# A graph network's second node layernorm computed inside the second edge layer instead of the last stage

## The chip, the cores and the metric

The kernel runs on one core of one Trainium2 chip. The metric is device time in microseconds (us) of one execution; lower is better. Engines are named as in the profile: PE is TensorE, DVE is VectorE, ACT is ScalarE, POOL is GpSimd, SP is SyncE (here it only issues transfers).

## The reference, cut to what matters

There are 50000 nodes with 128 features each, and 50000 edges. `gather` and `segment_sum` go by the edges' end points.

```python
h = maximum(layernorm(x), 0)
# layer 1: a degree-normalized graph convolution
deg = segment_sum(1, src);  dis = where(deg > 0, deg ** -0.5, 0)
w   = where(src == dst, 0, dis[src] * edge_weight * dis[dst])
x   = x + segment_sum(w * h[dst], src) + dis * dis * h
h = maximum(layernorm(x), 0)
# layer 2: edge filters, then an MLP on the nodes
filter = silu(edge_attr @ We1 + be1) @ We2 + be2
agg = segment_sum(h[src] * filter, dst)
out = x + h + (silu(agg @ Wn1 + bn1) @ Wn2 + bn2)
```

In the last line, `h` is the second layernorm of the node's own row. It is wanted twice: gathered by edges for the messages, and once for every node in the output.

## The kernel before

Nodes and edges are handled in groups of K = 10 tiles of 128 rows: 39 full groups and a tail of 80 rows. Each group has 5 pairs of tiles. The program is written engine by engine, with semaphores by hand. Five stages follow each other, with a barrier of all engines between them:

- **Stage 0** counts degrees with one-hot matmuls (DVE builds the one-hots) and makes constants. POOL splits the two biases b2e and b2n into bf16 terms, then waits for DVE's first row statistics and computes layernorm scales (`nodes_1.coefficients`).
- **Nodes 1** computes the first layernorm of all rows and writes two DRAM tables: `g_table` (what edges gather) and `z_table` (the row's running sum, scaled by its degree term, with the degree in a further column).
- **Edge layer 1** (`edge_layer(1)`): POOL gathers rows of `g_table` by edge (L657, an indirect transfer for each tile), PE sums rows with an equal key inside a tile, POOL adds the sums into `z_table` (L683, an indirect transfer that accumulates).
- **Edge layer 2** (`edge_layer(2)`, `mlp` is true): gathers rows of `z_table` by edge, normalizes the gathered rows (DVE `norm`, ACT `norm` to `normed`), makes filters on PE and ACT, multiplies (`send`, tile `message`), sums on PE, copies the sums on ACT (`sums`, L833), and POOL adds them into `m_table`.
- **Last stage**: the nodes' own second layernorm and the MLP. `LayernormNodes` `nodes_2` loads rows of `z_table` (`rows_n`), DVE takes statistics (L198), POOL computes coefficients, ACT normalizes 8 tiles of a group (L205) and POOL 2 tiles; PE transposes the aggregated rows `mn` (L1101), multiplies by Wn1 (L1108), adds the bias b2n by a matmul of first rows with bf16 terms (L1120), multiplies by Wn2 (L1124); DVE adds the result (L1033) and the scaled row (L1018); SP stores `out`. `on` is the ring of output rows, 8 groups deep.

In an edge layer POOL's program for each pair is, in this order: two gathers for the group after next; a wait until every earlier accumulating transfer has landed (`sums_added`); a wait for the pair's sums (`sums_ready`); two accumulating transfers. In the layer's tail, when no gathers are left, the pair is only the wait and the two transfers.

SP's program for a group of edge layer 2 is five `spread` loads (128 KB each, the keys laid across partitions; each waits for POOL and for DVE's comparisons), then five `ea` loads (50 KB each, waiting for PE). After the last group SP loads the first 8 groups of `z_table` rows for `nodes_2`, while POOL is still working off its last pairs.

DVE's program for group g of edge layer 2 goes over five pairs k: `send(g, k)`, `compare(g + 1, k)`, and after k = 2 `norm(g + 1)`, which waits until all ten gathers of group g + 1 have landed. ACT normalizes group g + 1 after k = 3.

In the last stage PE runs, for each pair p, `turn(p + 2)`, `hide(p + 1)`, the bias matmul and the two tiles' product with Wn2 for p. DVE statistics run six groups ahead (`AHEAD[2]`), loads eight.

Of the kernel before, what the change touches and what calls it, by code (L numbers as in the profile page):

```python
# [16 lines left out]
ALU = mybir.AluOpType  # L17
ACT = mybir.ActivationFunctionType
# [5 lines left out]
N = 50000  # L24
# [3 lines left out]
Q = 32  # L28
# [8 lines left out]
ACT_TILES = 8  # L37
AHEAD = {1: 4, 2: 6}
# [6 lines left out]
assert ACT_TILES == K - 2 and RING % 2 == 0 and NG % 2 == 1 and 2 < NG % RING < RING  # L45
assert max(AHEAD.values()) <= RING - 2
# [26 lines left out]
def build(nc, x, src, dst, src_by_tile, dst_by_tile, attr_t, edge_weight, we1, be1, we2, be2, wn1, bn1, wn2, bn2, out):  # L73
    main = P * T
    with ExitStack() as ctx:
# [27 lines left out]
        b2e, b2n = sb("b2e", [3 * Q, D]), sb("b2n", [3 * Q, D])  # L103
        b2e_terms, b2n_terms = sb("b2e_terms", [3 * Q, 2 * D], BF16), sb("b2n_terms", [3 * Q, 2 * D], BF16)
# [160 lines left out]
        with ExitStack() as ph:  # L265
# [24 lines left out]

            @block.sync
            def _(sp):
# [8 lines left out]
                for held, b in ((b2e, be2), (b2n, bn2)):  # L301
                    sp.dma_start(held[:, :], b.partition_broadcast(3 * Q)).then_inc(weights_in, 16)
# [13 lines left out]
            def _(pool):  # L316
# [21 lines left out]
                for b2, terms in ((b2e, b2e_terms), (b2n, b2n_terms)):  # L338
                    pool_steps.link(nc.gpsimd.tensor_copy(rest[:, :], b2[:, :]))
                    for quadrant in range(3):  # L340
                        pool_steps.link(nc.gpsimd.tensor_copy(terms[:, 0:D], rest[:, :]))
                        for at in range(quadrant + 1, 3):
                            later = slice(at * Q, (at + 1) * Q)
                            pool_steps.link(nc.gpsimd.tensor_copy(term[later, :], terms[later, 0:D]))
                            pool_steps.link(nc.gpsimd.tensor_tensor(rest[later, :], rest[later, :], term[later, :],
                                                                    ALU.subtract))
                    pool_steps.link(nc.gpsimd.tensor_copy(terms[:, D:2 * D], terms[:, 0:D]))
# [179 lines left out]
        def edge_layer(layer):  # L527
# [6 lines left out]
            with ExitStack() as ph:  # L534
# [33 lines left out]
                if mlp:  # L568
# [4 lines left out]
                    st, small, coef = buf("st", [P, K, 6]), buf("small", [P, 4, K]), buf("coef", [P, 2, 2, K])  # L573
                    eps_d = buf("eps_d", [P, K])
# [15 lines left out]
                def groups(eng, group, per_turn=None):  # L590

                    with eng.Fori(0, NG // 2 - 1) as i:
# [22 lines left out]
                def _(sp):  # L615
                    def group(g, i, b, tiles, n):
# [17 lines left out]
                        if mlp:  # L634
# [529 lines left out]
```

## Time and profile before

| what | value |
|---|---|
| time, median of 3 runs | 3232.0 us (3231.45 to 3232.93) |
| profiled execution: its span, from the first to the last instruction | 3241.6 us |
| POOL busy | 2412.7 us (74%) |
| DVE busy | 1434.2 us (44%) |
| PE busy | 1292.9 us (40%) |
| ACT busy | 888.2 us (27%) |
| mean DMA rate | 107 GB/s |

Of the profiled execution no time other than its span is given; it stands for that execution's own time. It is 9.6 us (0.3%) above the median. Busy times are sums over stages with different limits, so the rows further down are taken stage by stage. In the profile a name such as `rows_n<-z_table` is what an instruction writes and what it reads. `SPq` and `POOLq` are an engine's sequencer.

### The profile page before, as it was taken

The numbers are of one execution on the slowest core, as the hardware profiler recorded it, in microseconds if no ns is written. First come the engines' busy times: TensorE is split into PE (matmuls) and PEld (weight loads), VectorE is DVE, ScalarE is ACT, GpSimd is POOL, SyncE is SP. The second block draws the span as 40 slices with busy tenths as digits, with TensorE's granted clock in tenths as the row PEclk, the third lists the DMA queues.
The fourth block names the chain that finished last, engine by engine and source line by source line (L and its number), as shares of the span: only waits on it lengthen the run. The fifth ranks groups of instructions, "written<-read, shape, count | busy, mean of one in ns | idle before, by whom it ended". The sixth has DMA issues, their size and how long they took to land. (4 is left out here: it accounts for less than half of the span.)

```text
span 3241.6 us, 36615 instructions
## 1 busy us (share of the span) xinstructions
PE 1292.9 (40%) x5867; PEld 1005.3 (31%) x5867; DVE 1434.2 (44%) x6645; ACT 888.2 (27%) x2208; POOL 2412.7 (74%) x2658
## 2 busy tenths in 40 slices
PE   5300222222222222222144545353645454554899
PEld 3200122222222222222123434242433343333777
DVE  9999412121212121212134444444444343436888
ACT  7677100000000000000012212122222222224999
POOL 2255688888888888888758888888888888865786
PEclk9755555555555555555555655556556555556999
DMA  2199544444444444444334444444444444445885
GB/s 78 34 395 387 165 83 80 83 80 83 80 83 82 82 82 81 83 81 83 39 70 66 72 65 72 66 71 67 71 67 68 69 70 68 68 111 155 275 284 190
DMA packets 270215, 347.69 MB, mean 107 GB/s; under 512 B 41332, under 2 KB 227672, under 8 KB 270168
## 3 DMA queue, kind: packets, MB, share of 16 engines
q0 software_dynamic: 137600, 104.17, 24.6%
q1 hardware_dynamic: 132568, 243.06, 23.5%
q14 instruction: 37, 0.30, 0.0%
q8 instruction: 10, 0.16, 0.0%
HBM read 191.72 MB, written 155.34 MB: 107 GB/s over the span
## 5 line engine op out<-in xcount | busy, mean ns | idle before, releaser
L683 POOL DMA_INDIRECT m_table<-sums,sums_at x391 | 629.7, 1610 | 151.5 <-issue 114.6
L683 POOL DMA_INDIRECT z_table<-sums,sums_at x391 | 633.3, 1620 | 141.2 <-issue 113.4
L833 ACT ACTIVATE sums<-pair_sums 128x256 f32<-128x256 f32 x392 | 149.7, 382 | 2052.9 <-PE pair_sums L899 1976.8
L895 PE MATMUL pair_sums<-got,same 128*128 128x128 f32 x392 | 154.6, 498 | 1151.1 <-DMA got<-g_table,gather_at 890.9
L657 POOL DMA_INDIRECT got<-z_table,gather_at x391 | 405.3, 1037 | 130.4 <-issue 110.6
L657 POOL DMA_INDIRECT got<-g_table,gather_at x391 | 389.0, 995 | 119.1 <-issue 119.1
L895 PEld LDWEIGHTS pair_sums<-got,same 128*128 128x128 f32 x392 | 98.3, 311 | 1207.2 <-issue 1127.0
L702 DVE COPY gather_at<-dst_i 128x10 int32 (+2 forms) x40 | 7.2, 183 | 900.1 <-DMA got<-g_table,gather_at 895.1
L895 PE MATMUL pair_sums<-message,same 128*128 128x128 f32 x392 | 120.3, 406 | 634.2 <-DVE message L758 634.2
L726 DVE SCALAR_TENSOR_TENSOR junk<-spread,key,before 128x128 bf16<-128x128 int32 (+2 forms) x782 | 321.2, 411 | 0.0
L895 PEld LDWEIGHTS pair_sums<-message,same 128*128 128x128 f32 x392 | 95.6, 300 | 642.9 <-issue 599.4
L862 PE MATMUL hidden_p<-ea,w1e 50*128 50x256 f32 x392 | 213.6, 642 | 48.8 <-DMA ea<-in_attr_t 48.8
L744 DVE TENSOR_SCALAR eps_d<-got 128x10 f32<-128x10 f32 (+1 forms) x40 | 9.0, 226 | 492.1 <-DMA got<-z_table,gather_at 492.1
L874 PE MATMUL filter_p<-w2e,hidden 128*128 128x128 f32 (+1 forms) x782 | 182.5, 379 | 0.8 <-ACT hidden L822 0.8
L198 DVE BATCH_NORM_STATS2 st_n<-rows_n 128x6 f32<-128x128 f32 (+1 forms) x782 | 169.2, 275 | 23.7 <-DMA rows_n<-z_table 23.6
L205 ACT ACTIVATE gt<-rows_n,coef_n 128x128 f32<-128x128 f32 x391 | 152.4, 479 | 63.6 <-POOL coef_n L142 63.6
L874 PEld LDWEIGHTS filter_p<-w2e,hidden 128*128 128x128 f32 (+1 forms) x782 | 162.5, 289 | 1.6 <-ACT hidden L822 1.6
L724 DVE TENSOR_SCALAR same<-spread,key,weight 128x128 f32<-128x128 int32 (+1 forms) x391 | 151.5, 389 | 25.9 <-DVE key L709 12.3
L813 ACT ACTIVATE normed<-got,coef 128x128 f32<-128x128 f32 x391 | 154.2, 481 | 21.7 <-DVE coef L142 21.7
L758 DVE TENSOR_TENSOR message<-normed,filter_p 128x256 f32<-128x256 f32 x196 | 81.9, 418 | 160.4 <-ACT normed L813 96.9
L205 ACT ACTIVATE on<-rows_n,coef_n 128x128 f32<-128x128 f32 x313 | 144.1, 507 | 15.3 <-DVE coef_n L142 15.2
L721 DVE TENSOR_SCALAR same<-spread,key 128x128 f32<-128x128 int32 (+1 forms) x391 | 131.8, 337 | 7.0 <-DMA spread<-in_dst_by_tile 7.0
(155 smaller groups left out, 3367.2 us busy)
## 6 DMA issues: line engine op xcount, KB each, us to landing
z_table<-zt SPq DMA_DIRECT2D x39, 660.0 KB, 8.6
rows_n<-z_table SPq DMA_DIRECT2D x39, 660.0 KB, 8.3
rows_n<-in_x SPq DMA_DIRECT2D x39, 640.0 KB, 6.6
g_table<-gt SPq DMA_DIRECT2D x39, 640.0 KB, 7.2
spread<-in_src_by_tile SPq DMA_DIRECT2D x195, 128.0 KB
m_table<-zeros SPq DMA_DIRECT2D x195, 128.0 KB
spread<-in_dst_by_tile SPq DMA_DIRECT2D x195, 128.0 KB
mn<-m_table SPq DMA_DIRECT2D x39, 640.0 KB, 6.6
```

What stands on the lines that cost most here:

```text
L198: last = nc.vector.bn_stats(self.st[0:n, b * K + j, :], self.rows[0:n, b, j, 0:D])
L205: last = nc.scalar.activation(to[0:n, b, j, :], self.rows[0:n, b, j, 0:D], ACT.Relu, scale=self.coef[0:n, 0, at:at + 1], bias=self.coef[0: ...
L657: pool.indirect_dma_start(got[0:n, b, j, :], None, table[:, :], bass.IndirectOffsetOnAxis(gather_at[0:n, b, j:j + 1], axis=0)).then_inc(go ...
L683: pool.indirect_dma_start(sums_table[:, :], bass.IndirectOffsetOnAxis(sums_at[0:n, b, j:j + 1], axis=0), sums[0:n, b, j, :], None, compute ...
L721: nc.vector.tensor_scalar(same[0:n, b, k, at:at + others], theirs, mine, None, ALU.is_equal)
L724: nc.vector.tensor_scalar(same[0:n, b, k, at:at + others], theirs, mine, weight[0:n, b, j:j + 1], ALU.is_equal, ALU.mult)
L726: last = nc.vector.scalar_tensor_tensor(out=junk[0:n, (b + k) % 2, at:at + others], in0=theirs, scalar=mine, in1=before[0:n, at:at + other ...
L813: last = nc.scalar.activation(normed[0:n, b, j, :], got[0:n, b, j, 0:D], ACT.Relu, scale=coef[0:n, b, 0, j:j + 1], bias=coef[0:n, b, 1, j: ...
L833: nc.scalar.activation(sums[0:n, b, pair[0]:pair[-1] + 1, 0:D], pair_sums[(b + k) % 2][0:n, 0:len(pair) * D].rearrange("p (j d) -> p j d", ...
L862: nc.tensor.matmul(hidden_p[(b + k) % 2][:, 0:cols], w1e[:, :], ea[:, b, 2 * k * P:2 * k * P + cols], start=True, stop=True).then_inc(hid_ ...
L874: last = nc.tensor.matmul(bank_[0:n, m * D:(m + 1) * D], hidden[:, (b + k) % 2, m * n:(m + 1) * n], w2e[:, :], start=False, stop=(m == len ...
L895: last = nc.tensor.matmul(bank_[0:n, 0:D], same_[:, 0:n], data[0], start=True, stop=(len(pair) == 1))
```

## The change

The nodes' second layernorm moves into edge layer 2. In each group of that layer SP also loads the ten tiles of the nodes' own `z_table` rows (`zr`); DVE takes their statistics with those of the gathered rows, the coefficients are computed for 20 columns instead of 10, ACT normalizes ten more tiles (`un`), and a new DVE step `skip_part` adds the scaled row and the output bias b2n. SP stores the result into `g_table`, which is free by then. At the end of the layer SP loads the first 16 groups of it back (`uo`, ring of DEEP = 16).

The last stage keeps the MLP: PE without the bias matmul, ACT without the layernorm, one DVE addition for each pair into `uo`, POOL idle. SP loads `mn` as before and `uo` 14 groups ahead. Stage 0 loses the bf16 terms of b2n on POOL and gains 38 indirect transfers on POOL (`trial_transfers`) that touch only scratch tables and rows of `x`; nothing reads what they bring. The diff, cut to its core:

```diff
+            def trial_transfers(pool):
+                def put(table, n, c, width, op=None):
+                    how = {"compute_op": op} if op else {}
+                    pool.indirect_dma_start(table, at(n, c), zeros[0:n, 0:width], None, **how).then_inc(trial_done, 16)
+                def get(n, c, m, table, width):
+                    pool.indirect_dma_start(trial_got[0:n, m, 0:width], None, table, at(n, c)).then_inc(trial_done, 16)
+                nc.gpsimd.iota(trial_at[:, :], [[P, 2 * K]], base=0, channel_multiplier=1).then_inc(trial_set, 1)
+                pool.wait_ge(trial_set, 1)
+                for c in range(4):
+                    put(trial_rows[:, :], P, c, D)
...
+                for c in range(4, 7):
+                    put(trial_rows[:, :], P // 2, c, D)
+                for c in range(7, 10):
+                    put(trial_rows[:, :], P - 1, c, D)
+                pool.wait_ge(trial_done, 16 * 18)
+                for c in range(2):
+                    put(trial_rows[:, :], P // 2, c, D, ALU.add)
...
+                for m in range(4):
+                    get(P - 1, m, m, x[:, :], D)
+                pool.wait_ge(trial_done, 16 * 38)
@@ stage 0, POOL
-                for b2, terms in ((b2e, b2e_terms), (b2n, b2n_terms)):
...
+                trial_transfers(pool)
                 for b in range(0, AHEAD[1], 2):
                     nodes_1.coefficients(nc.gpsimd, pool_steps, b, b, b // 2, 2, K, P, "scale")
@@ edge layer 2, SP, between the spread loads and the ea loads of a group
+                            if not isinstance(g, int) or g >= 2:
+                                sp.wait_ge(u_ready, g - 1)
+                                sp.sem_inc(waited, 1)
+                                sp.dma_start(node_rows(g_table, g - 2, K), un[:, b, :, :]).then_inc(u_stored[b], 16)
+                            sp.dma_start(zr[0:n, b, 0:tiles, :], node_rows(z_table[0:N, :], g, tiles)
+                                         ).then_inc(rows_in[b], 16)
@@ edge layer 2, SP, after the last group
-                        for b in range(RING):
-                            nodes_2.load(sp, b, 0, b, K, P)
+                        for g in (NG - 1, NG):
+                            sp.wait_ge(u_ready, g + 1)
+                            n = size(g)[1]
+                            sp.dma_start(node_rows(g_table, g, size(g)[0]), un[0:n, g % 2, 0:size(g)[0], :]
+                                         ).then_inc(u_stored[g % 2], 16)
+                        for b in range(2):
+                            sp.wait_ge(u_stored[b], 16 + 16 * len(range(b, NG + 1, 2)))
+                        for slot in range(DEEP):
+                            sp.dma_start(uo[:, slot, :, :], node_rows(g_table, slot, K)).then_inc(u_in[slot], 16)
@@ edge layer 2, DVE
                     def norm(g, i, b, tiles, n):
+                        both = 2 * tiles
+                        dve.wait_ge(rows_in[b], i * 16 + 16)
+                        for j in range(tiles):
+                            nc.vector.bn_stats(st[0:n, tiles + j, :], zr[0:n, b, j, 0:D])
+                        nc.vector.tensor_copy(eps_d[0:n, tiles:both], eps_d_all[0:n, bass.ds(g * K, tiles)])
+                        nc.vector.tensor_copy(r_now[0:n, b, 0:tiles], r_all[0:n, bass.ds(g * K, tiles)])
                         dve.wait_ge(gathered[b][0], i * 16 * K + 16 * tiles)
...
+                    def skip_part(g, i, b, tiles, n):
+                        dve.wait_ge(u_normed, g + 1)
+                        here = un[0:n, b, 0:tiles, :]
+                        for j in range(tiles):
+                            last = nc.vector.scalar_tensor_tensor(
+                                out=un[0:n, b, j, :], in0=zr[0:n, b, j, 0:D], scalar=r_now[0:n, b, j:j + 1],
+                                in1=un[0:n, b, j, :], op0=ALU.mult, op1=ALU.add)
+                        steps.link(last)
+                        nc.vector.tensor_tensor(here, here, b2n[0:n, :].unsqueeze(1).to_broadcast([n, tiles, D]),
+                                                ALU.add).then_inc(u_ready, 1)
@@ edge layer 2, DVE group, after compare of pair k
+                            if mlp and k == 1:
+                                skip_part(g, i, b, tiles, n)
                             if mlp and nxt and k == 2:
                                 norm(g + 1, i + b, 1 - b, nxt, nxt_n)
@@ edge layer 2, ACT norm, after the ten gathered tiles
                         last.then_inc(normed_ready, 1)
+                        act.wait_ge(u_stored[b], i * 16 + 16)
+                        for j in range(tiles):
+                            at = tiles + j
+                            last = nc.scalar.activation(
+                                un[0:n, b, j, :], zr[0:n, b, j, 0:D], ACT.Relu,
+                                scale=coef[0:n, b, 0, at:at + 1], bias=coef[0:n, b, 1, at:at + 1])
+                        last.then_inc(u_normed, 1)
@@ last stage, SP
+                for g in range(RING):
+                    load(g)
+                for g in range(NG + 1):
+                    tiles, n = size(g)
                     sp.wait_ge(out_ready, g + 1)
+                    if g + RING <= NG:
+                        load(g + RING)
+                    sp.dma_start(node_rows(out, g, tiles), uo[0:n, g % DEEP, 0:tiles, :]).then_inc(rows_out[g % DEEP], 16)
+                    before_, to = g - 2, g - 2 + DEEP
+                    if before_ >= 0 and to <= NG:
+                        tiles, n = size(to)
+                        sp.wait_ge(rows_out[to % DEEP], 16 * (before_ // DEEP + 1))
+                        sp.dma_start(uo[0:n, to % DEEP, 0:tiles, :], node_rows(g_table, to, tiles)
+                                     ).then_inc(u_in[to % DEEP], 16)
@@ last stage, DVE
+                def group(g, i, b, tiles, n):
+                    dve.wait_ge(u_in[b], i * 16 + 16)
+                    for k, js in enumerate(pairs(tiles)):
+                        here = uo[0:n, b, js[0]:js[-1] + 1, :]
+                        dve.wait_ge(branch_summed, g * PAIRS + (k + 3))
+                        last = nc.vector.tensor_tensor(here, out_p[(b + k) % 2][0:n, 0:len(js) * D].rearrange(
+                            "p (j d) -> p j d", d=D), here, ALU.add).then_inc(branch_added, 1)
+                    dve.wait_ge(branch_added, g * PAIRS + (len(pairs(tiles)) + 2))
+                    dve.sem_inc(out_ready, 1)
@@ last stage, PE
                         pe.wait_ge(branch_added, p + 1)
-                        nc.tensor.matmul(bank_[0:n, 0:len(js) * D], first_rows[:, 0:n], b2n_terms[:, 0:len(js) * D],
-                                         start=True, stop=False, skip_group_check=True)
```

Also gone from the last stage: ACT's `norm_turns`, POOL's whole program, DVE's `stage_r`, `add_x1` and statistics, and SP's loads of `z_table`.

## Rows read from the trace of the kernel before

**Rows 1.** Stretches: us; PE, PEld, DVE, ACT, POOL busy; PE clock, DMA share, GB/s.

```profile
1635.00:2953.00 1318.00, 642.85 (x2542) 482.13 (x2542) 586.28 (x3049) 312.75 (x792) 1035.49 (x783) 0.56 0.42 71
2960.00:3241.00 281.00, 252.66 (x1761) 207.68 (x1761) 237.63 (x880) 253.22 (x697) 215.26 (x571) 0.99 0.79 258
```

**Rows 2.** The page's costliest groups: POOL's indirect transfers.

```profile
L683 POOL DMA_INDIRECT m_table<-sums,sums_at x391 | 629.7, 1610 | 151.5 <-issue 114.6
...
L657 POOL DMA_INDIRECT got<-z_table,gather_at x391 | 405.3, 1037 | 130.4 <-issue 110.6
L657 POOL DMA_INDIRECT got<-g_table,gather_at x391 | 389.0, 995 | 119.1 <-issue 119.1
```

**Rows 3.** Waits, edge layer 2, 1700 to 2800 us: total, times, longest.

```profile
DVE eps_d L744 <- DMA got<-z_table,gather_at: 451.6, 34, 15.2
POOL m_table L683 <- issue: 100.5, 327, 1.1
```

**Rows 4.** Timeline of the last stage, PE and DVE: start, duration, instruction.

```profile
2964.32 1.12 PE L1101 MATMUL mt_p<-ident,mn 128*128 128x128 f32 x4 [42.16 <-DMA mn<-m_table]
...
2970.10 0.27 PE L1120 MATMUL out_p<-b2n_terms,first_rows 96*128 96x256 bf16 x1
...
2970.21 0.61 PE L1124 MATMUL out_p<-w2n,hidden 128*128 128x128 f32 x4
...
2973.73 0.27 PE L1120 MATMUL out_p<-b2n_terms,first_rows 96*128 96x256 bf16 x1
...
3238.09 0.35 DVE L1018 SCALAR_TENSOR_TENSOR on<-rows_n,r_now,on 80x128 f32<-80x128 f32 x1
```

**Rows 5.** Waits, last stage, 2960 to 3200 us.

```profile
PEld out_p L1120 <- DVE on L1033: 47.2, 95, 2.4
```

**Rows 6.** Timeline of POOL, stage 0.

```profile
126.40 0.24 POOL L124 TENSOR_TENSOR small_n<-st_n 128x20 f32<-128x20 f32 x1 [103.59 <-DVE st_n L198]
```

**Rows 7.** Timeline of POOL, first pair of edge layer 2.

```profile
1673.35 0.95 POOL L657 DMA_INDIRECT got<-z_table,gather_at  x1 [11.61 <-ACT normed L813]
...
1676.50 1.64 POOL L683 DMA_INDIRECT m_table<-sums,sums_at  x1 [0.94 <-ACT sums L833]
```

**Rows 8.** Groups by form, edge layer 2, 1700 to 2800 us: busy, mean ns.

```profile
L813 ACT ACTIVATE normed<-got,coef 128x128 f32<-128x128 f32 x340 | 134.0, 482 | 0.0
...
L746 DVE BATCH_NORM_STATS2 st<-got 128x6 f32<-128x128 f32 x340 | 68.8, 279 | 0.0
```

**Rows 9.** Groups by form, last stage, 2960 to 3200 us.

```profile
L1018 DVE SCALAR_TENSOR_TENSOR on<-rows_n,r_now,on 128x128 f32<-128x128 f32 x261 | 94.9, 402 | 0.0
```

**Rows 10.** Groups by form, DVE, 0 to 160 us.

```profile
L115 DVE TENSOR_TENSOR q<-q,d_all 128x391 f32<-128x391 f32 x3 | 1.8, 589 | 0.1
```

**Rows 11.** Timeline of DVE, one group's wait for gathers in edge layer 2.

```profile
2818.23 0.17 DVE L744 TENSOR_SCALAR eps_d<-got 128x10 f32<-128x10 f32 x1 [12.74 <-DMA got<-z_table,gather_at]
...
2824.60 0.41 DVE L758 TENSOR_TENSOR message<-normed,filter_p 128x256 f32<-128x256 f32 x1
```

**Rows 12.** Timeline of SP's issues, end of edge layer 2.

```profile
2871.71 4.87 SPq L192 DMA_DIRECT2D rows_n<-z_table  x8
```

**Rows 13.** Timeline of POOL, edge layer 2, one pair and the end.

```profile
2826.17 1.01 POOL L657 DMA_INDIRECT got<-z_table,gather_at  x1 [0.30 <-issue]
...
2830.78 1.59 POOL L683 DMA_INDIRECT m_table<-sums,sums_at  x1 [0.30 <-issue]
...
2874.48 1.63 POOL L683 DMA_INDIRECT m_table<-sums,sums_at  x1 [0.31 <-ACT sums L833]
...
2885.30 1.63 POOL L683 DMA_INDIRECT m_table<-sums,sums_at  x1 [4.69 <-DMA m_table<-sums,sums_at]
...
2951.70 1.44 POOL L683 DMA_INDIRECT m_table<-sums,sums_at  x1 [2.65 <-DMA m_table<-sums,sums_at]
```

**Rows 14.** DMA queues, stage of nodes 1, 162 to 324 us.

```profile
DMA packets 13851, 63.35 MB, mean 391 GB/s; under 512 B 1542, under 2 KB 1622, under 8 KB 13846
```

**Rows 15.** Timeline of DVE, tail group of edge layer 2.

```profile
2920.98 0.16 DVE L740 TENSOR_TENSOR sums_at<-key,detour 80x1 int32<-80x1 f32 x1 [10.14 <-POOLq L677]
```

More of the change, by code:

```diff
@@ L588, in pairs, with groups @@
                     return [range(j, min(j + 2, tiles)) for j in range(0, tiles, 2)]
-                def groups(eng, group, per_turn=None):
-                    with eng.Fori(0, NG // 2 - 1) as i:
+                def groups(eng, group, per_turn=None, first=0):
+                    for g in range(2 * first):
+                        group(g, g // 2, g % 2, K, P)
+                    with eng.Fori(first, NG // 2 - 1) as i:
                         if per_turn is not None:
@@ L791, in _ @@
                         norm(0, 0, 0, K, P)
-                    groups(dve, group, 2 * (3 + (1 + ln_steps if mlp else 0)))
-                    if mlp:
-                        for b in range(AHEAD[2]):
-                            nodes_2.stats(dve, b, 0, b, range(K), P).then_inc(nodes_2.stats_ready, 1)
-                        for b in range(0, AHEAD[2], 2):
-                            nodes_2.coefficients(nc.vector, steps, b, b, b // 2, 2, K, P)
+                    groups(dve, group, 2 * (3 + (2 + ln_steps if mlp else 0)))
                 @block.scalar
@@ L950, in pair_ahead, with deep_groups @@
                 return (g * PAIRS + k, i, b, k, pairs(tiles)[k], n) if k < len(pairs(tiles)) else None
+            def deep_groups(eng, group):
+                with eng.Fori(0, NG // DEEP) as i:
+                    for b in range(DEEP):
+                        group(i * DEEP + b, i, b, K, P)
+                for g in range(NG // DEEP * DEEP, NG + 1):
+                    group(g, g // DEEP, g % DEEP, *size(g))
             @block.sync
             def _(sp):
-                def load(g, i, b, tiles, n):
-                    sp.dma_start(mn[0:n, b, 0:tiles, :], node_rows(m_table[0:N, :], g, tiles)).then_inc(sums_in[b], 16)
@@ L957, in _ @@
-                for b in range(RING):
-                    load(b, 0, b, K, P)
-                    if b == 0:
-                        for spare in range(RING):
-                            sp.dma_start(z_table[N + spare:N + spare + 1, :], zeros[0:1, 0:ZW]
-                                         ).then_inc(rows_out[spare], 16)
-                def group(g, i, b, tiles, n):
-                    sp.wait_ge(out_ready, g + 1)
-                    if to := node_group_ahead(g, i, b, RING):
-                        load(*to)
-                        nodes_2.load(sp, *to)
-                    sp.dma_start(node_rows(out, g, tiles), on[0:n, b, 0:tiles, :]).then_inc(rows_out[b], 16)
```

191 lines of the change are left out of this document (72 added, 119 removed).

## The prediction

> **The bound.** I read the stretches first, then the waits, then the timelines of the two stages that the change touches. Edge layer 2 takes 1318 us, and POOL is busy in 1035 of them, DVE in 586, ACT in 313 [rows 1]. POOL's remaining time is not waiting: a tile costs 1.61 us for the accumulating transfer, 1.04 for the gather, and 0.30 us of issue before each [rows 2], so a group of ten costs 32.5 us, and 39 groups 1266. Before its accumulating transfers it sat idle 327 times for issue alone, 0.31 us on average and never over 1.1, while DVE waited for the gathers 34 times, 13.3 us each [rows 3]. So in this layer work on DVE and ACT is free as long as it stays inside that 13.3 us, and whatever lengthens a POOL group by 1 us costs 39 us.
>
> In the last stage nobody rests: in 281 us PE is busy 253, ACT 253, DVE 238, POOL 215, and the DMA share is 0.79 [rows 1]. Between two bias matmuls three pairs apart lie 3.63 us, so where nothing is late a pair takes 1.21 us on PE. From the first transposition to the last addition lie 273.8 us [rows 4]; over 196 pairs that is 1.40 us each. The difference is waiting, and the largest wait of PE's weight loads there is for DVE's addition [rows 5], whose engine also does statistics and scaled rows.
>
> **Stage 0.** POOL stands idle for 103.6 us before DVE's first statistics arrive [rows 6]. The bf16 terms of b2n go from it, and 38 indirect transfers come in. At the price of the dearest transfer, 1.61 + 0.30 us [rows 2], these are 73 us; five waits for landings at 2.7 us each, the longest uncovered wait of the layer's tail being 2.65 [rows 13], add 13. That is 86 us, and 51 + 13 = 64 at the price of a gather, so I cost them at nothing; the cover is the idle stretch, and all beyond 103.6 us would be paid in full. Nine of the 38 move 127 rows and five 64, shapes that no row shows; that is what the 17 us between are for.
>
> **Layer start.** At the start of edge layer 2 POOL does wait for compute: 11.6 us for the first normalized group and 0.9 for the first sums [rows 7]. DVE now takes ten more statistics before the first coefficients, 10 x 0.279 us, and ACT normalizes ten more tiles before it copies the first sums, 10 x 0.482 us [rows 8]. Together 7.6 at these means; neighbours on one engine overlap a little, so I take 7, with 3 and 9 as bounds.
>
> **Layer, compute.** In edge layer 2 DVE gets, per group, ten scaled rows at 0.402 us [rows 9], one addition over 1280 elements (1.9 us, scaled up from 0.589 us for 391 [rows 10]), ten statistics at 0.279 [rows 8] and two small copies (0.17 each, as the small step in [rows 11]): 9.1 us. All of it lies before the wait for gathers. ACT's ten tiles push back its next filter step, and with it DVE's next `send`, by at most 4.8 us. The sum, 13.9, would fill the 13.3; but these means count overlapping neighbours twice (the whole norm, ten statistics and some twenty small steps, took 6.4 us from 2818.23 to 2824.60 [rows 11]), and part of ACT's 4.8 falls where DVE already waits for filters. I cost it at nothing; without the cover each us over is 39.
>
> **Layer, contention.** POOL works beside a busier DVE. A gather takes 0.995 us in layer 1 and 1.037 in layer 2 [rows 2], 0.42 us a group, while DVE has become busier. Some 9 us more of DVE work a group could cost nothing or again 0.5; I take 0.15, so 6 us in all, bounds 0 and 20. What the Trainium skill says on this (SBUF — State Buffer, Who interferes with whom) is that a DVE instruction with two SBUF inputs holds up a GpSimd instruction that reads SBUF, and it infers that descriptor writing is not held up by it; by that the term would be 0 and the sum 6 us lower. No row here separates the two.
>
> **Layer, transfers.** Each group gets a load of 660 KB and a store of 640 KB in one burst behind the fifth `spread` load. At the 391 GB/s that the stage of nodes 1 reached with such blocks [rows 14] the burst lasts 3.4 us. The place where it can hurt is `sums_added`: POOL's pair waits until the accumulating transfers before it have landed. Uncovered, that landing takes up to 2.65 us [rows 13]; covered by two gathers with their issue (2 x 1.34 us) and the next issue it just fits, with some 0.3 us to spare. What a burst can do shows at the layer's end: SP issues 8 loads of `z_table` rows at 2871.71 [rows 12], and the pair of 2874.48 landed so late that the next began only at 2885.30, after 4.69 us of idling instead of 0.30 [rows 13]. That queue was four times as long as a group's, 13.5 us of data. So the bounds are 0 and 4.4 us a group. I take 0.3: the fifth `spread` waits for the comparison behind the first `send` after the norm, so it goes out some 2 us after 2824.60 [rows 11], when POOL begins the pair's gathers (2826.17); the burst then lasts until about the time when the second accumulating transfer (2830.78) starts to move data [rows 13]. What it slows most are gathers, which have 13 us to spare. That is 12 us. The SP waits it adds (`u_ready`) are for a step that DVE finished most of a group earlier; behind them queue the `ea` loads, needed half a group later.
>
> **Layer end.** SP used to load 8 groups behind its last `ea`. Now it first waits for the tail's `skip_part`. DVE is released for the tail group at 2920.98 [rows 15], so the 16 loads of `uo`, 10.5 MB or 27 us at 391 GB/s, start at about 2926 and lie on POOL's last pairs until 2951.70. A pair without cover takes 6.05 us (two times 1.55, one issue, 2.65); in the burst above it took 10.8 (2874.48 to 2885.30) [rows 13]. Two and a half pairs at 4.75 more are 12, less the 4.4 of the old burst: 8 us, bounds 2 and 14.
>
> **Last stage.** PE loses the bias matmul, 0.11 us from its start to the next [rows 4]: a pair comes to 1.10 us, 196 pairs to 216. ACT and DVE lose more than half of their work and no longer set the pace; the rows come from loads issued 8 and 14 groups ahead. With 4 us for filling the pipeline and the last addition, and 4 us of leftover waits, 224 us stand against 273.8: a gain of 50. Its bounds are 54 (no wait left) and 22 (the bias alone, all waits stay).
>
> **Sum**, against the profiled execution's 3241.6 us: 0 + 7 + 6 + 12 + 8 - 50 = -17, or 3224.6. That execution lies 9.6 us above the median of the runs, so the prediction for the median is 3215 us.
>
> **The rivals.** (B) The burst stalls POOL in every group. From 0.74 us of stall a group on (0.3 + 17/39) the change gains nothing. For it speaks the 4.69 us row and the margin of 0.3 us; against it the phase worked out above and that only one pair stalled under a queue four times as long. With 1.5 us a group the time is 3215 + 39 x 1.2 = 3262; with the full 4.4 us it is 3375. The Trainium skill speaks for this one (DMA: Bandwidth & Descriptors, Queues, rings and completion order): each DMA engine takes turns between the queues that have work for it, a packet at a time, so a small transfer beside a bulk one waits behind bulk packets; the trace agrees with 4.69 us.
>
> (C) The last stage loses its bias matmul but its waits stay, because loads and stores of 1.9 MB a group are still what it waits for: gain 22, time 3243. Against it: at 1.10 us a pair the stage needs about 350 GB/s while `uo` loads run, below 391, and 16 groups lie there already.
>
> (D) DVE's chain in edge layer 2 outgrows the gathers: 13.9 against 13.3 at face value is 0.6 us a group, 23 us, time 3238.
>
> (E) The test transfers outlast their idle stretch, for the 127-row shapes: 20 us late gives 3235.
>
> **Chances.** 0.2%, about what a measurement of this kernel tells from no change, is 6.5 us: the band is 3225.5 to 3238.5. My forecast case has 0.70, of which 0.08 lies inside the band (0.3 to 0.7 us more a group); its own range is 3186 to 3232. B has 0.18, all slower; C 0.05, slower; D and E 0.07, of which 0.04 inside the band. Faster 0.62, same 0.12, slower 0.26. The range of 8 in 10 goes from 3190 (almost no stall, contention or late loads) to 3262 (B with 1.5 us).
>
> **Signs.** Right: POOL's stretch from its first gather in edge layer 2 to its last transfer grows by 20 to 40 us; POOL's idle time before accumulating transfers stays mostly 0.30; DVE's wait for gathers shrinks to a few us but does not vanish; POOL's idle stretch in stage 0 is shorter, with DVE's end unmoved; the last stage runs at about 1.10 us a pair with PE's weight loads hardly waiting. Wrong: repeated idling of POOL behind `m_table` transfers (B); PE waiting for `mn` or DVE for `uo` (C); POOL waiting for ACT's sums or for normalized rows throughout (D); DVE's statistics waiting on nothing while POOL is late for them (E).

## The result, and the profile after

The changed kernel takes 3318.6 us (median of 4 runs, 3314.9 to 3326.2) against 3232.5 us for the kernel before: slower by a ratio of 1.0263, 95% interval 1.0248 to 1.0278. The forecast was 3215 us with a range up to 3262. The profiled execution has a span of 3316.4 us, 74.8 more than before. Read in order of time, from one stage's first instruction to the next one's, it comes out as follows:

| stretch | before, us | after, us | difference |
|---|---|---|---|
| start to the first gather of edge layer 1 | 344.1 | 365.8 | +21.7 |
| from there to the first gather of edge layer 2 | 1292.4 | 1288.9 | -3.5 |
| to POOL's first accumulating transfer of the layer | 40.0 | 35.0 | -5.0 |
| from there to its last | 1275.2 | 1387.1 | +111.9 |
| to the end | 289.9 | 239.5 | -50.4 |

The stretches of edge layer 2 and of the last stage, columns as in [rows 1]:

```profile
1654.00:3080.00 1426.00, 728.86 (x2542) 535.52 (x2542) 816.16 (x3819) 456.25 (x1175) 1059.74 (x783) 0.52 0.49 106
3086.00:3316.00 230.00, 218.76 (x1565) 207.24 (x1565) 83.13 (x196) 167.76 (x392) 0.00 (x0) 0.97 0.82 289
```

POOL's busy time in the layer has grown by 24 us only [rows 1], the layer by 107: most of the loss is POOL standing idle. The page's groups of POOL's transfers, the last column again the idle time before them, place it:

```profile
L752 POOL DMA_INDIRECT m_table<-sums,sums_at x391 | 637.8, 1631 | 240.5 <-issue 175.5
...
L726 POOL DMA_INDIRECT got<-z_table,gather_at x391 | 421.5, 1078 | 124.1 <-issue 116.4
```

Against [rows 2] the idle time before accumulating transfers is 89 us more, that before gathers 6 less. The waits from 1700 to 2800 us:

```profile
DVE eps_d L819 <- DMA got<-z_table,gather_at: 201.6, 30, 8.2
POOL m_table L752 <- issue: 145.8, 303, 3.9
DVE gather_at L771 <- issue: 94.5, 15, 6.9
```

DVE still waits 6.7 us a time for the gathers [rows 3], so its longer program sets nothing here. One group in the timeline, SP's issues (SPq) and POOL together, shows the idling:

```profile
2015.69 0.33 SPq L685 DMA_DIRECT2D spread<-in_dst_by_tile  x1
2016.29 0.36 SPq L694 DMA_DIRECT2D g_table<-un  x1
...
2016.85 0.33 SPq L695 DMA_DIRECT2D zr<-z_table  x1
...
2018.05 1.61 POOL L752 DMA_INDIRECT m_table<-sums,sums_at  x1 [0.31 <-issue]
2019.97 1.58 POOL L752 DMA_INDIRECT m_table<-sums,sums_at  x1 [0.30 <-issue]
2021.86 1.01 POOL L726 DMA_INDIRECT got<-z_table,gather_at  x1 [0.30 <-issue]
2023.17 0.98 POOL L726 DMA_INDIRECT got<-z_table,gather_at  x1 [0.30 <-issue]
2026.50 1.71 POOL L752 DMA_INDIRECT m_table<-sums,sums_at  x1 [2.36 <-issue]
```

The third pair of the group begins 2.36 us late where [rows 13] has 0.30, though ACT had copied its sums some 27 us before. The profile gives this wait no releaser here; in the late burst below it names the landing of `m_table` transfers. This is the pattern of the layer: over the 30 groups between 1800 and 2850 us POOL's idle time before the five pairs averages 0.31, 0.31, 2.35, 0.41 and 0.31 us (all five 0.3 before). A group takes 35.5 us instead of 32.65. What the third pair waits for is the landing of the second pair's transfers, those of 2018.05 and 2019.97. The DMA queues in the three microseconds after the first of these (q0 is POOL's queue, q1 SP's; packets, MB, share of 16 engines), and the transfers' landing between 1700 and 2800 us (count, KB, median us from issue):

```profile
q1 hardware_dynamic: 238, 1.03, 96.1%
q0 software_dynamic: 17, 0.03, 3.5%
...
zr<-z_table SPq DMA_DIRECT2D x32, 660.0 KB, 6.9
g_table<-un SPq DMA_DIRECT2D x32, 640.0 KB, 4.3
```

The kernel before in the same three microseconds of a group (2828.84 to 2831.84 us):

```profile
q0 software_dynamic: 198, 0.17, 34.1%
q1 hardware_dynamic: 219, 0.18, 19.6%
```

From 2018 to 2021 us POOL's queue moves next to nothing, although it has gathers and accumulating transfers under way; SP's bulk has the engines. In the trace's packets, on average over the groups, the bulk begins 1.3 us and ends 7.1 us after its first issue.

Stage 0, POOL (first two lines of the test transfers that show the pattern, the last, and what they delay) and DVE's one-hots beside them:

```profile
25.17 2.36 POOL L305 DMA_INDIRECT trial_short<-zeros,trial_at  x1 [0.30 <-issue]
27.83 2.36 POOL L305 DMA_INDIRECT trial_short<-zeros,trial_at  x1 [0.30 <-issue]
...
142.08 2.55 POOL L308 DMA_INDIRECT trial_got<-in_x,trial_at  x1 [0.30 <-issue]
150.20 0.31 POOL L124 TENSOR_TENSOR small_n<-st_n 128x20 f32<-128x20 f32 x1 [5.57 <-DMA trial_got<-in_x,trial_at]
```

```profile
25.46 1.94 DVE L442 TENSOR_SCALAR hot_r<-iota_r,r_now 128x391 bf16<-128x391 f16 x8
...
28.12 1.93 DVE L442 TENSOR_SCALAR hot_r<-iota_r,r_now 128x391 bf16<-128x391 f16 x8
```

The instruction that stood at 126.40 us [rows 6] now starts at 150.20 and waits for the test transfers. Of the 38, 18 take about 2.36 us. The two shown come 2.66 us apart, just the 2.66 us of DVE's turn, and they end 0.13 and 0.14 us after the turn's `hot_r`. The first three (18.60 to 22.44 us) took 1.20, 0.98 and 1.05, though the second of them lay wholly beside `hot_r` as well.

The nine transfers of 127 rows cost most. Three of them on POOL, two turns of `hot_r` beside such transfers, and DVE's first statistics, which came at 122.31 us in the kernel before:

```profile
73.69 4.86 POOL L305 DMA_INDIRECT trial_rows<-zeros,trial_at  x1 [0.30 <-issue]
87.20 5.14 POOL L305 DMA_INDIRECT trial_rows<-zeros,trial_at  x1 [8.65 <-issue]
...
136.38 2.55 POOL L308 DMA_INDIRECT trial_got<-in_x,trial_at  x1 [5.80 <-issue]
```

```profile
74.67 5.10 DVE L442 TENSOR_SCALAR hot_r<-iota_r,r_now 128x391 bf16<-128x391 f16 x8
...
88.49 5.07 DVE L442 TENSOR_SCALAR hot_r<-iota_r,r_now 128x391 bf16<-128x391 f16 x8
...
132.72 7.80 DVE L198 BATCH_NORM_STATS2 st_n<-rows_n 128x6 f32<-128x128 f32 x40
```

The nine take 3.35 us on average, and twice POOL stands idle between two of them where its program has no wait, 8.65 and 5.80 us. With these 13.9 us beyond the usual 0.30 they cost 44 us. All eight one-hot instructions of DVE that took over 1 us (a `hot_r` takes 0.31 in the median) lie beside these nine.

The layer's start, its end and the last stage, to be set beside [rows 7, 12, 13 and 4]:

```profile
1685.21 0.95 POOL L726 DMA_INDIRECT got<-z_table,gather_at  x1 [5.22 <-ACT normed L899]
...
1689.74 1.71 POOL L752 DMA_INDIRECT m_table<-sums,sums_at  x1 [2.33 <-ACT sums L926]
...
3035.03 11.18 SPq L713 DMA_DIRECT2D uo<-g_table  x16
...
3044.34 1.55 POOL L752 DMA_INDIRECT m_table<-sums,sums_at  x1 [7.60 <-DMA m_table<-sums,sums_at]
...
3054.65 1.55 POOL L752 DMA_INDIRECT m_table<-sums,sums_at  x1 [6.91 <-DMA m_table<-sums,sums_at]
...
3064.79 1.55 POOL L752 DMA_INDIRECT m_table<-sums,sums_at  x1 [6.73 <-DMA m_table<-sums,sums_at]
3070.81 1.55 POOL L752 DMA_INDIRECT m_table<-sums,sums_at  x1 [2.61 <-DMA m_table<-sums,sums_at]
...
3089.44 1.12 PE L1123 MATMUL mt_p<-ident,mn 128*128 128x128 f32 x4 [55.80 <-DMA mn<-m_table]
...
3101.85 0.61 PE L1144 MATMUL out_p<-w2n,hidden 128*128 128x128 f32 x4
...
3102.95 0.61 PE L1144 MATMUL out_p<-w2n,hidden 128*128 128x128 f32 x4
...
3311.84 0.29 DVE L1077 TENSOR_TENSOR uo<-out_p,uo 80x128 f32<-80x128 f32 x1 [0.23 <-DVE uo L1077]
```

Three pairs at the layer's end wait for landings beside the 16 loads. In the last stage a pair takes 1.10 us, and from the first transposition to the last addition it takes 222.4 us.

### The profile page after: what moved, and what is told of

The parts are those of the page before. It is cut to its first block and busy times, and to the rows that moved or that the text cites. A ratio compares the mean times of both kernels' runs of the same rounds, so it can differ in the third digit from the quotient of the medians.

```text
span 3316.4 us, 35491 instructions
## 1 busy us (share of the span) xinstructions
PE 1346.8 (41%) x5671; PEld 1057.6 (32%) x5671; DVE 1525.0 (46%) x6734; ACT 946.4 (29%) x2286; POOL 2304.2 (69%) x2115
## 5 line engine op out<-in xcount | busy, mean ns | idle before, releaser
L752 POOL DMA_INDIRECT m_table<-sums,sums_at x391 | 637.8, 1631 | 240.5 <-issue 175.5
L726 POOL DMA_INDIRECT got<-z_table,gather_at x391 | 421.5, 1078 | 124.1 <-issue 116.4
L985 PE MATMUL pair_sums<-message,same 128*128 128x128 f32 x392 | 131.6, 439 | 507.5 <-DVE message L845 507.1
L985 PEld LDWEIGHTS pair_sums<-message,same 128*128 128x128 f32 x392 | 103.3, 323 | 523.0 <-issue 493.1
L964 PE MATMUL filter_p<-w2e,hidden 128*128 128x128 f32 (+1 forms) x782 | 210.2, 423 | 133.4 <-ACT hidden L915 133.4
L952 PE MATMUL hidden_p<-ea,w1e 50*128 50x256 f32 x392 | 233.6, 697 | 50.3 <-DMA ea<-in_attr_t 50.3
L964 PEld LDWEIGHTS filter_p<-w2e,hidden 128*128 128x128 f32 (+1 forms) x782 | 181.6, 321 | 144.2 <-ACT hidden L915 144.1
L1077 DVE TENSOR_TENSOR uo<-out_p,uo 128x256 f32<-128x256 f32 x196 | 83.1, 424 | 195.6 <-PE out_p L1144 195.3
L906 ACT ACTIVATE un<-zr,coef 128x128 f32<-128x128 f32 x391 | 154.1, 480 | 0.0
L952 PEld LDWEIGHTS hidden_p<-ea,w1e 50*128 50x128 f32 x392 | 96.5, 305 | 94.2 <-DMA ea<-in_attr_t 50.7
```

The source lines that it names most:

```text
L726: pool.indirect_dma_start(got[0:n, b, j, :], None, table[:, :], bass.IndirectOffsetOnAxis(gather_at[0:n, b, j:j + 1], axis=0)).then_inc(go ...
L752: pool.indirect_dma_start(sums_table[:, :], bass.IndirectOffsetOnAxis(sums_at[0:n, b, j:j + 1], axis=0), sums[0:n, b, j, :], None, compute ...
L906: last = nc.scalar.activation(un[0:n, b, j, :], zr[0:n, b, j, 0:D], ACT.Relu, scale=coef[0:n, b, 0, at:at + 1], bias=coef[0:n, b, 1, at:at ...
L952: nc.tensor.matmul(hidden_p[(b + k) % 2][:, 0:cols], w1e[:, :], ea[:, b, 2 * k * P:2 * k * P + cols], start=True, stop=True).then_inc(hid_ ...
L964: last = nc.tensor.matmul(bank_[0:n, m * D:(m + 1) * D], hidden[:, (b + k) % 2, m * n:(m + 1) * n], w2e[:, :], start=False, stop=(m == len ...
L985: last = nc.tensor.matmul(bank_[0:n, 0:D], same_[:, 0:n], data[0], start=True, stop=(len(pair) == 1))
```

## The experiments

The theory was that SP's bulk holds up POOL's queue until it is over (rival B), with the test transfers (rival E) as a second loss. Rivals: POOL's group is longer because DVE and ACT are busier; only the amount of the bulk counts and not its place; the size of its packets counts. Before stood at 3232 to 3238 us in every comparison.

**Test transfers alone.**

```diff
-                trial_transfers(pool)
```

> The changed kernel without the 38 test transfers of stage 0; nothing else differs. If they outlast POOL's idle stretch and push everything behind them (rival E of the prediction), the first gather of edge layer 1 comes back from 365.8 us to about 344, and the time falls by 20 to 23 us, to 3296 to 3299. If something else in the changed program makes stage 0 or nodes 1 longer (the later constants, the longer layout), the time stays within 5 us of 3318. Edge layer 2 stays as it is either way: about 35.5 us a group.

3297.2 us, 21.4 less (ratio to before 1.0201, 1.0183 to 1.0218). The first gather of edge layer 1 is back at 342.25 us, from 365.82. This loss is settled, and it is separate.

**Half the bulk.**

```diff
-sp.dma_start(node_rows(g_table, g - 2, K), un[:, b, :, :])
+sp.dma_start(node_rows(g_table, g - 2, K)[0:1, 0:1, :], un[0:1, b, 0:1, :])
```

> The changed kernel, but in the 38 groups of the loop SP stores one row of 512 B instead of the 640 KB of finished rows; the load of 660 KB, all waits and all work of DVE and ACT stay. Left out: the finished rows of these groups don't reach the table, so the last stage adds old rows. Burst theory: what holds POOL's third pair of each group is the bulk on SP's queue, so with half the bytes its idle time falls from 2.35 us to between 0.3 and 1.2 and the time by 1.2 to 2.2 us in each of 38 groups: 45 to 85 us, 3234 to 3273. Compute theory (POOL's groups are longer because DVE and ACT are busier beside them): the stall stays at 2 us or more and the time within 10 us of 3318.

3256.8 us, 61.8 less. The third pair's idle time falls to 0.70 us. DVE and ACT do what they did, so their work as the cause of the stall falls. Half the bytes also end sooner, so this run doesn't tell the amount of the bulk from its place.

**The bulk later.**

```diff
+sp.wait_ge(issued, g * PAIRS - (2 * PAIRS - 2))    # SP, ahead of the store
...
+pool.sem_inc(issued, 1)                            # POOL, behind a pair's two transfers
```

> The changed kernel with the same bytes at another moment: POOL counts up a semaphore behind the two accumulating transfers of every pair, and SP holds the store and the load of a group until the second pair's are issued, some 5 us later than before. Burst theory, with the place deciding: the second pair's rows have then mostly been moved when the bulk starts, the gathers that follow have time to spare, and the stall of the third pair falls from 2.35 us to under 1; the time falls by 45 to 80 us, to 3238 to 3273. If it is the amount and not the place, the stall only moves to the fourth pair or stays, and the time is 3305 to 3335. Compute theory: no change of the stall, 3310 to 3325.

3349.2 us, 30.6 more: a miss. The timeline shows why:

```profile
2025.40 1.61 POOL L755 DMA_INDIRECT m_table<-sums,sums_at  x1 [0.30 <-issue]
2025.50 0.35 SPq L697 DMA_DIRECT2D g_table<-un  x1
...
2034.43 1.61 POOL L755 DMA_INDIRECT m_table<-sums,sums_at  x1 [2.94 <-DMA m_table<-sums,sums_at]
```

POOL's count behind the two transfers went up when the first of them began, not when the second had been issued. So the bulk came 2.0 us later and not 5, the worst place so far: the third pair idles 3.18 us on average.

**Without DVE's new step.**

```diff
-for j in range(tiles): last = nc.vector.scalar_tensor_tensor(out=un[0:n, b, j, :], ...)
-nc.vector.tensor_tensor(here, here, b2n[0:n, :]...).then_inc(u_ready, 1)
+dve.sem_inc(u_ready, 1)
```

> The changed kernel without the ten scaled additions and the bias addition that DVE makes in every group; left out is the scaled row and the output bias in the result, all transfers and waits stay. Contention theory: POOL's transfers that run beside these 4.2 us of DVE work are 0.2 to 0.9 us longer each, about 0.5 us a group, so the time falls by 12 to 30 us, to 3289 to 3307, while the stall of the third pair stays at 2 us or more. If these longer transfers come from the burst as well and not from DVE, the time stays within 8 us of 3318. Compute theory of the stall: it falls by 1 us or more and the time by over 40.

3307.3 us, 11.2 less, just under what contention gave. POOL's transfers of a group sum to 26.23 us instead of 27.22, but its idle time beyond 0.3 us grows from 2.2 to 3.0: most of what the transfers gained was given back in the wait for the landing.

**The bulk alone, in the kernel before.**

```diff
+sp.dma_start(node_rows(g_table, g, K), zeros[:, :].rearrange("p (k d) -> p k d", d=D)).then_inc(bulk[b], 16)
+sp.dma_start(nodes_2.rows[:, RING - 2 + b, :, :], node_rows(z_table[0:N, :], g, K)).then_inc(bulk[b], 16)
```

> The kernel before, with nothing of the change but its bulk: in each of the 39 full groups of edge layer 2 SP also stores 640 KB (zeros, into the table that nobody reads any more) and loads 660 KB of rows that nobody uses, between the spread and the ea loads, as in the changed kernel. DVE and ACT do nothing more than before. Bulk theory: POOL's third pair of each group now waits 2 to 3 us more for the landing of the second, and the time rises by 39 times that, 78 to 117 us, to 3310 to 3350. If the stall needs the busier DVE or ACT as well, it is under 0.5 us a group and the time under 3252.

3276.9 us, 43.7 more (ratio 1.0143, 1.0120 to 1.0166): between the two expectations. The bulk stalls POOL with nothing else added, but by 1.1 us a group, not 2 to 3. Its place differs: it is issued 1.90 us ahead of the second pair's first transfer and not 1.65, and its last packet comes 6.7 us after that and not 7.1.

**Two halves.** As in the late burst, but POOL counts behind a pair's gathers, and SP holds the store for the third pair's, the load for the fourth pair's.

> The changed kernel with the store and the load of a group apart and timed by POOL: POOL counts up behind the two gathers of every pair (the count goes up when the first of them begins, going by the run with the late burst, where the count behind two transfers went up when the first of these began), SP holds the store for the third pair's gathers and the load for the fourth pair's. Bulk theory with the place deciding: the bulk of some 2 us then falls on gathers, which have time to spare, the rows of the pair before have been moved, and the next pair's come after it: POOL's idle time before each pair stays under 0.6 us and the time falls by 60 to 90 us, to 3229 to 3259. If only the amount counts, POOL still idles 2 us a group, in one pair or in two, and the time is 3305 to 3330.

3305.4 us, 13.2 less: a miss too. Again POOL's count came early; on average the store went out 1.3 us behind the start of the second pair's first transfer, the load 3.4 us behind the third pair's. POOL idles beyond 0.3 us by 1.3 us in the third pair and by 0.9 in the fourth. To split the bulk is no cure by itself.

**Five pieces beside the spread loads.** Two tiles of store and of load behind each `spread` load.

> The changed kernel with store and load cut into five pieces of two tiles each (128 and 132 KB, 1 KB in a packet instead of 5), one of each behind every spread load, some 6.5 us apart. Bulk theory: a piece lasts 0.7 us, so no pair's landing comes more than about 0.7 us later, of which 0.3 are spare; idle time of 0.3 to 0.7 us before each pair, the time falls by 45 to 100 us, to 3219 to 3274. If only the amount counts: 2 us a group spread over the five pairs, 3305 to 3330.

3290.9 us, 27.6 less, between the two expectations; idle time beyond 0.3 us is 1.9 us a group, nearly all in the second and fifth pairs.

**The same pieces at the old place.**

> The same ten pieces with 1 KB in a packet, but all at the old place, one behind the other. If POOL's queue starves because each of its rows of 512 B waits for packets of 5 KB, it now gets its turn five times as often and the stall of the third pair falls from 2.35 us to under 1.2: 3255 to 3285. If the queue that has the bulk is served until it is empty, whatever its packets, the stall stays at 2 us or more: 3305 to 3335.

3297.2 us, 21.4 less, again between the two; 2.0 us a group. Packets of 1 KB instead of 5 help little. That their size has no part in the stall isn't shown: the bulk's last packet now comes 6.4 us after the start of the second pair's first transfer, 0.9 later than in the changed kernel, and the third pair idles 1.86 us all the same, not more than 2.35.

**At the pairs' starts.** From here on the stalls were read against the moment at which the bulk ends.

```diff
+sp.wait_ge(added, g * PAIRS + (PAIRS + 1))    # the second pair; then the store
...
+sp.wait_ge(added, g * PAIRS + (PAIRS + 2))    # the third pair; then the load, behind the third ea load
```

> The changed kernel with the store and the load of a group apart and early in a pair: SP holds the store until POOL has seen the first pair's landing (0.4 us before the second pair's accumulating transfers begin) and the load until the same moment of the third pair, behind the third ea load. In the runs so far the stall went with the moment at which the bulk ended, measured from the start of the second pair's first accumulating transfer: bulk ended at 4.8 us and the pair behind it was 1.1 us late (the kernel before with the bulk), at 5.5 and 2.0 (the changed kernel), at 6.2 and 2.9 (late burst). End theory: here each half ends some 2.9 us after the pair's start, before the pair's second transfer moves its rows, so POOL's idle time stays under 0.6 us in every pair and the time falls by 55 to 85 us, to 3233 to 3264. Amount theory (each microsecond of bulk costs POOL about 0.4 us wherever it lies, as in the pieces and the two bursts): 1.3 us or more of idling stay in a group, 3285 to 3315.

3228.3 us, 90.3 less, 5 more than the end theory gave (ratio to before 0.9991, 0.9982 to 1.0001). The timeline, SP and POOL:

```profile
2025.22 0.36 SPq L697 DMA_DIRECT2D g_table<-un  x1
...
2026.27 1.61 POOL L759 DMA_INDIRECT m_table<-sums,sums_at  x1 [0.30 <-issue]
2028.19 1.59 POOL L759 DMA_INDIRECT m_table<-sums,sums_at  x1 [0.30 <-issue]
...
2031.85 0.36 SPq L707 DMA_DIRECT2D zr<-z_table  x1
...
2032.85 1.62 POOL L759 DMA_INDIRECT m_table<-sums,sums_at  x1 [0.30 <-issue]
...
2039.45 1.85 POOL L759 DMA_INDIRECT m_table<-sums,sums_at  x1 [0.31 <-ACT sums L933]
```

The same bytes, and no pair idles more than 0.33 us on average; a group takes 33.0 us. With the late burst and the two halves, where the bulk was moved or split and lay worse, this settles that the place decides. Measured from the start of the second pair's first transfer, means over the groups:

| kernel | bulk issued | last packet | idle beyond 0.3 us in a group |
|---|---|---|---|
| pairs' starts, store | -1.0 | 2.4 | 0.05 (both halves) |
| half the bulk (load) | -1.2 | 3.05 | 0.4 (third pair) |
| two halves, store | 1.3 | 4.55 | 1.3 (third pair) |
| before, with the bulk | -1.9 | 4.8 | 1.1 |
| after | -1.65 | 5.45 | 2.2 |
| late burst | 0.3 | 6.15 | 3.2 |

The rows of the two halves and of the kernel before with the bulk tell the place from the amount: 640 KB that end at 4.55 us cost as much as 1300 KB that end at 4.8. For packets of 5 KB the stall goes by and large with the end, and not with the amount or the moment of issue; the pieces of 1 KB in one place (6.4 us, 2.0 us a group) lie off this line.

**The loads of finished rows in the last stage.**

```diff
-for slot in range(DEEP): sp.dma_start(uo[:, slot, :, :], node_rows(g_table, slot, K))...   # layer's end
 for g in range(RING):
     load(g)
+    load_uo(g)
+for slot in range(RING, DEEP): load_uo(slot)                                               # last stage
```

> The changed kernel with the 16 loads of finished rows moved from the end of edge layer 2 into the last stage, where SP issues them in turn with the first 8 loads of aggregated rows and 8 more behind these. Theory: at the layer's end they hold up the landing of three pairs by 4.3 us each; without them the last transfer of POOL comes 12 to 14 us earlier behind its first, while the last stage loses 0 to 4 us at its start: 3304 to 3310. Rival: the last stage, whose transfers have to bring 1.9 MB a group, falls behind without the 16 groups that lay there: its 238 us grow by more than is gained, 3318 or more.

3310.2 us, 8.4 less, but the ratio to before (1.0245, 1.0228 to 1.0262) overlaps that of after. The profile is clearer: from POOL's first to its last accumulating transfer it takes 1374.7 us instead of 1387.1, no pair at the end waits longer than 2.8 us, and the rest lasts 239.9 us instead of 239.5.

**All three edits.**

> The changed kernel without the test transfers, with store and load at the start of the second and third pair, and with the loads of finished rows in the last stage: the three edits that each shortened it by itself, 21.4, 90.3 and 8.4 us. If their parts of the loss are separate, the gains add: 3318.6 - 120 = 3198 us, 3190 to 3207, about 1% under the kernel before. Rival: they share a part (stage 0 shifted in time changes nothing, but the layer's end does, since without the stalls POOL's last pairs meet other transfers): 3207 to 3220.

3191.9 us, ratio to before 0.9869 (0.9850 to 0.9887). The gains add, to 126.6 us where the parts sum to 120.1 (by the ratios to before, 127 and 114): 1.3% faster than the kernel before.

**At the pairs' starts, without DVE's new step.**

> The run with store and load at the pairs' starts, and there without DVE's ten scaled additions and bias addition per group; left out is the scaled row and the output bias in the result. With the stalls gone a group takes 33.0 us against 32.65 in the kernel before, and POOL's transfers there sum to 26.96 against 26.58 us. Contention theory: these 0.4 us come from DVE's new step beside POOL's transfers; without it a group is back at 32.6 to 32.7 and the time falls by 11 to 17 us, to 3211 to 3217. Rival: they come from the bulk itself or from the other new work, and the time stays within 5 us of 3228.

3204.7 us, 23.6 less, or 28 by the two ratios (0.9905 against 0.9991): more than either theory gave. POOL's transfers by form from 1800 to 2850 us, at the pairs' starts with the step, then without it:

```profile
L759 POOL DMA_INDIRECT m_table<-sums,sums_at x318 | 525.6, 1653 | 98.0 <-issue 91.6 <-ACT sums L933 6.4
L733 POOL DMA_INDIRECT got<-z_table,gather_at x316 | 330.2, 1045 | 96.3 <-issue 90.5 <-DMA m_table<-sums,sums_at 5.8
```

```profile
L759 POOL DMA_INDIRECT m_table<-sums,sums_at x325 | 522.3, 1607 | 99.0 <-issue 97.5 <-ACT sums L926 1.5
L733 POOL DMA_INDIRECT got<-z_table,gather_at x324 | 331.4, 1023 | 98.7 <-issue 93.6 <-DMA m_table<-sums,sums_at 5.2
```

46 and 22 ns a transfer, ten of each: 0.7 us a group. A group takes 32.4 us, less than the 32.65 of before, where this step doesn't exist; why it is less was not tried.

## Why the prediction was wrong

- **Layer, transfers** is the step that failed: 0.3 us a group, 12 us in all. Measured is 2.2 us a group, and 90.3 us come back when the same bytes lie elsewhere. The bounds (0 to 4.4) held, and the row of 4.69 us in [rows 13] was the right row; the working that led away from it was wrong. The phase was forecast well (2 us ahead of the pair, measured 1.65). The length was not: 3.4 us at the rate of [rows 14], counted from the issue, against 7.1 from the first issue to the last packet, of which 1.3 pass before the first packet. And "what it slows most are gathers" missed that the pair's transfers go through the same queue as those gathers, which gets 3.5% of the engines meanwhile. So rival B, given 0.18, was the case, 0.7 us a group beyond its likelier figure. The Trainium skill (DMA: Bandwidth & Descriptors, Queues, rings and completion order) was cited for B: a DMA engine empties a whole packet of several descriptors before it turns to another queue. That POOL's queue waits fits. How the turns are shared no run here shows: with the profile's packets cut from 5 KB to 1 the stall was 0.2 us a group less, although the bulk ended 0.9 us later.
- **Stage 0**, costed at nothing: 21.4 us. Rival E had the right size (20), and its reason, the 127-row shapes, is borne out by the trace. From 18.60 to 150.20 us POOL's test transfers lasted 131.6 us where 86 were forecast, and 44 of these are the nine transfers of 127 rows with the idling between them, priced at 17. At the 2.36 us of the others POOL would have been done some 23 us earlier, at 127 us, where [rows 6] has 126.40 (an estimate from these rows); no run took these nine away alone. The other 29 took 2.10 us on average, not 1.61, because rows of edge layers, where DVE is less busy, were taken for their price. And "DVE's end unmoved" failed: its first statistics came 10.4 us later, and without the test transfers they are back at 120.73 us, so the transfers hold up DVE's loop. The Trainium skill (SBUF — State Buffer, Who interferes with whom) says that a `tensor_scalar` in one of DVE's two-port modes takes a port pair that GpSimd needs, for the whole instruction. The step of 2.66 us agrees with it; the transfer of 0.98 us beside `hot_r` doesn't, and no row shows the mode of `hot_r`. That DVE's loop in turn holds up the transfers was argued from the step, not tried.
- **Layer, contention**, 6 us with bounds 0 and 20: POOL's transfers in the layer grew by 24 us, and DVE's new step is worth 24 to 28 us once the stalls no longer cover it, both above the bound. In the changed kernel itself most of that hid in the wait for the landing (the step is worth 11.2 us there). Against the kernel before, the transfers at the pairs' starts are only 0.4 us a group longer, 16 us, within the bounds. The rule weighed in the prediction, the same section of the Trainium skill, infers that a DVE instruction with two SBUF inputs doesn't hold up descriptor writing; the runs disagree, since accumulating transfers that overlap the bias addition take 2.10 us on average and all others 1.60 (at the pairs' starts, 32 and 286 of them).
- **Layer, compute** at nothing: right. DVE's wait for gathers shrank to 6.7 us and stayed.
- **Layer start**, 7 us more: it was 5.0 less. The wait for the first normalized rows fell from 11.6 to 5.2 us, since DVE no longer stands still there (below).
- **Layer end**, 12 us for the 16 loads, 8 net of the old burst: taking the loads away brought 8.4 us by the medians and 12.4 by the profile, about the size of the term.
- **Last stage**, a gain of 50 us: right, 50.4. A pair takes 1.10 us, as worked out, and the stretch 222.4 us where 224 were forecast; rival C falls.

## What to carry to other kernels

In this layer a bulk transfer cost by the moment at which it ended, measured against the small transfers whose landing the engine that sets the pace waits for. With the same bytes the kernel was 86 us slower than before or level with it, so look for such a wait's margin (0.3 us here) before you add a transfer, and place the transfer by the waiting engine's own progress. Price an operation by rows in which the other engines are as busy as they will be, not by the same operation in another stage, and a shape that no row shows (127 rows here) as an open risk.

## What had not been expected of the hardware

A semaphore that POOL counts up behind indirect transfers went up before they had been worked off: 0.1 us after the first of two began in the group shown (late burst; 0.3 on average), and with two gathers between as well, 1.3 us after (two halves).

DVE lost time on its own program. In the changed kernel it stands idle 6.3 us with no releaser at every second group, at the turn of its loop (94.5 us in 15 times above; at the same place before, 0.4 us at most), and the trace shows 79 packets, 0.65 MB, of an instruction queue between 1700 and 2800 us; before, one of 0.02 MB. Off the path this cost nothing: at the pairs' starts DVE still idles up to 5.5 us there, while POOL's idle time before a pair averages 0.33 us at most. At the start of edge layer 2 it is the other way round; before, DVE's timeline had

```profile
1650.67 0.23 DVE L736 TENSOR_SCALAR detour<-key,spare_row 128x10 f32<-128x10 f32 x1 [2.26 <-remote]
...
1664.03 0.18 DVE L124 TENSOR_TENSOR small<-st 128x10 f32<-128x10 f32 x1 [6.73 <-remote]
```

and after, the same steps follow one another without a gap. That both are instructions being fetched is only argued; it was not tried.

Beside the nine test transfers of 127 rows one-hots of DVE took 1.5 to 1.9 us (a `hot_r` takes 0.31 in the median), and POOL idled up to 8.65 us with no wait in its program. Their rows went in small packets: 1905 of 8 bytes for each of the two that accumulate, none of them in the transfers of 64 and 128 rows.
